# An adaLN block with a ternary feed-forward: a front in halves of two sequences, an earlier value product, and another order in the last group

**Trace summary.** One profiled execution on the slowest core, in us unless ns is written; L12 is line 12 of the kernel. 1 busy time (PEld: TensorE's weight loads), 2 busy tenths in 40 slices (PEclk: granted clock), 3 DMA queues, 4 the chain that ended last, 5 costly groups with the idle time before them and its releaser, 6 DMA issues.

```text
span 359.3 us, 5896 instructions
## 1 busy us (share of the span) xinstructions
PE 345.5 (96%) x1962; PEld 294.5 (82%) x1962; DVE 227.0 (63%) x387; ACT 221.8 (62%) x560; POOL 149.7 (42%) x138
## 2 busy tenths in 40 slices
PE   8899999999999999999999999999759999999995
PEld 7788888888888889888888888888648888788875
DVE  5776756645455655346646435677875876667796
ACT  2663376567567656756674765577358745965593
POOL 2671339547346845734773761576251100000000
PEclk9999999999999999999999999999989999999999
DMA  6943003100302110210300030001000000000002
GB/s 178 368 163 117 3 0 117 60 3 2 115 2 69 48 58 0 73 44 0 117 0 0 0 117 0 0 0 61 1 0 2 0 2 0 0 2 1 0 32 88
DMA packets 12323, 16.53 MB, mean 46 GB/s; under 512 B 705, under 2 KB 8977, under 8 KB 12305
## 3 DMA queue, kind: packets, MB, share of 16 engines
q1 hardware_dynamic: 12160, 16.17, 13.7%
q10 hardware_dynamic: 144, 0.13, 0.1%
HBM read 15.25 MB, written 1.05 MB: 45 GB/s over the span
## 4 chain that ended last, share of the span: by engine, by line
PE 68%; issue 20%; DVE 7%; ACT 2%; POOL 1%; DMA 1%; POOLq 0%; ACTq 0%; DVEq 0%
PE bank L1180 16%; PE bank L1182 15%; PE bank L1181 15%; PE bank L1264 8%; PE bank L1247 7%; PE bank L1253 3%; DVE yT L908 1%; DVE raw_qk L793 1%; DMA xt<-in_x_dram 1%; DVE stats L771 1%; PE bank L1380 1%; POOL rstd L375 1%; DVE o_lo L898 1%; PE bank L1401 1%; ACT o_hi L516 1%
## 5 line engine op out<-in xcount | busy, mean ns | idle before, releaser
L380 POOL TENSOR_TENSOR prob<-prob,rinv 128x512 f32<-128x512 f32 x32 | 37.2, 1163 | 54.3 <-DVE rinv L977 53.8
L555 ACT ACTIVATE prob<-bank,negmax 128x128 f32<-128x128 f32 x128 | 45.4, 366 | 20.3 <-DVE negmax L962 20.3
L516 ACT ACTIVATE o_hi<-bank,bias 128x512 fp32r<-128x512 f32 x32 | 22.0, 688 | 30.1 <-PE bank L1264 29.7
L1264 PEld LDWEIGHTS bank<-probT,vals 128*128 128x128 f32 x256 | 33.6, 192 | 3.5 <-issue 0.6
L898 DVE SCALAR_TENSOR_TENSOR o_lo<-bank,bias,o_hi 128x512 fp32r<-128x512 f32 x32 | 23.8, 745 | 18.7 <-ACT o_hi L516 18.7
L1264 PE MATMUL bank<-probT,vals 128*128 128x128 f32 x256 | 34.0, 276 | 0.3 <-ACT vals L521 0.2
L346 POOL TENSOR_TENSOR wqk_lo<-raw_qk,wqk_hi 128x512 fp32r<-128x512 f32 x16 | 21.2, 1326 | 19.6 <-ACT wqk_hi L477 16.5
L472 POOL TENSOR_TENSOR xr<-raw_qk,xt 128x256 f32<-128x256 f32 x1 | 0.7, 722 | 68.7 <-ACT raw_qk L758 68.7
L962 DVE TENSOR_REDUCE negmax<-bank 128x4 f32<-128x512 f32 x32 | 21.8, 681 | 9.3 <-PE bank L1247 9.3
L1180 PE MATMUL bank<-o_hi,wo_hi 128*128 128x512 f32 x64 | 25.9, 405 | 0.3 <-DVE o_lo L898 0.3
L1180 PE MATMUL bank<-wv_hi,x_hi 128*128 128x512 f32 x62 | 26.1, 420 | 0.0
(11 more groups left out here) (211 smaller groups left out, 982.7 us busy)
## 6 DMA issues: line engine op xcount, KB each, us to landing
raw_qk<-in_L_cond_qkv_w_dram SPq DMA_DIRECT2D x6, 512.0 KB, 4.6
raw_v<-in_L_cond_qkv_w_dram SPq DMA_DIRECT2D x4, 512.0 KB, 4.1
raw_o<-in_L_cond_out_w_dram SPq DMA_DIRECT2D x4, 512.0 KB, 3.6
xt<-in_x_dram SPq DMA_DIRECT2D x2, 512.0 KB, 4.4
xr<-in_L_cond_ada_w_dram SPq DMA_DIRECT2D x1, 1024.0 KB, 8.7
raw_w<-in_L_cond_ffn_w_dram SPq DMA_DIRECT2D x2, 512.0 KB, 7.5
t_raw<-in_L_ffn_W_fc_dram SPq DMA_DIRECT2D x4, 256.0 KB, 3.7
t_raw<-in_L_ffn_W_proj_dram SPq DMA_DIRECT2D x4, 256.0 KB, 3.9
```

The lines of the kernel that those rows point to most:

```text
L380: nc.gpsimd.tensor_tensor(e, e, rinv[:, j % 2, :].unsqueeze(2).broadcast_to([P, SQ, P]), ALU.mult).then_inc(norm_done, 1)
L516: nc.scalar.activation(hi, psum, ACT.Identity, bias=bias[:, bass.ds(at, 1)]).then_inc(hi_sem, 1)
L555: e = nc.scalar.activation(prob[:, j % 2, s, :], bank[BS][:, s * P:(s + 1) * P], ACT.Exp, bias=negmax[:, j % 2, s:s + 1], accum_out=rowsum ...
L1264: m = nc.tensor.matmul(bank[BO][:, s * P:(s + 1) * P], vals[:, b, h], probT[:, s, :], start=True, stop=True)
```

**Starting point.**

| | before |
|---|---|
| time, median of 3 runs | 361.0 us (360.92 to 361.19) |
| time of the profiled execution | 361.12 us |
| its span | 359.3 us |
| PE busy | 345.5 us, 96% |
| PEld busy | 294.5 us, 82% |
| DVE busy | 227.0 us, 63% |
| ACT busy | 221.8 us, 62% |
| POOL busy | 149.7 us, 42% |
| mean of a PE matmul 128x512 at L1181 (output product) | 397 ns |
| mean granted TensorE clock | 0.995 |

**Computes.**

```python
# x: (8, 128, 256) f32, cond: (8, 256); D = 256, 16 heads of 128
ada = (cond @ ada_w + ada_b)[:, None, :]
shift1, scale1, gate1, shift2, scale2, gate2 = jnp.split(ada, 6, axis=-1)
x1 = _ln(x) * (1.0 + scale1) + shift1
q, k, v = split_heads(x1 @ qkv_w + qkv_b)
attn = softmax(q @ k.T * 128 ** -0.5)                 # per sequence and head
x = x + gate1 * ((attn @ v) @ out_w + out_b)
x2 = _ln(x) * (1.0 + scale2) + shift2
y = x + gate2 * (gelu(x2 @ ffn_w1 + ffn_b1) @ ffn_w2 + ffn_b2)
w1, w2 = _ternary_weight(W_fc), _ternary_weight(W_proj)   # groups of 64 values: round(w / mean|w|), clipped to -1..1, times the mean
h = jnp.square(jax.nn.relu(y @ w1.T))
return x_in + y_ffn                                    # y_ffn = rms_norm(h) @ w2.T, x_in the input x
```

**Change tried.**

- **Front.** The first four sequences come in two transfers of two, and statistics, reciprocal root and normalisation run in two halves. The one that is added to both scales goes into the bias before the products instead of into the sums after them. Two small loads are issued by ScalarE; the second four sequences are loaded after the rest of the first q and k weights. The counts of identity transposes that TensorE works through between its first steps change from 14, 12, 16 to 9, 14, 13. The first query takes its products with the remainder of the weights later. GpSimd no longer waits for the normalisation ahead of its first weight remainder.
- **Pair units.** The value product and p7 come ahead of p5.
- **Last group.** Ternary scale, comparisons, signs and values come one to three units earlier (signs j = 3 instead of 5, values 4 instead of 7; the cast in every group in unit 1 instead of 2). The parts of w2 are made in units 2, 2, 6 and 7. Statistics of the first quad are taken in one piece in unit 6 and the normalisation precedes the reciprocal of the row sums in unit 7. TensorE transposes the normalised quad first, and the value product of the last unit follows the first feed-forward product.

```diff
@@ sync
-            sp.dma_start(xt[:, 0:SQ, :], x[0:SQ].rearrange("b t d -> t b d")).then_inc(x_in[0], 16)
-            sp.dma_start(crow, cond).then_inc(cond_in, 16)
-            sp.dma_start(arow, ada_b.rearrange("(n p) -> n p", p=P)).then_inc(arow_in, 16)
+            for h in range(2):
+                s = slice(h * SQ // 2, (h + 1) * SQ // 2)
+                sp.dma_start(xt[:, s, :], x[s].rearrange("b t d -> t b d")).then_inc(x0_in[h], 16)
...
-            sp.dma_start(xt[:, SQ:B, :], x[SQ:B].rearrange("b t d -> t b d")).then_inc(x_in[1], 16)
             for s in range(2):
                 sp.dma_start(raw_qk[:, s * KD:(s + 1) * KD, P:HG * P], qkv_v[0, s][:, :, P:HG * P]).then_inc(wqk_in, 16)
+            sp.dma_start(xt[:, SQ:B, :], x[SQ:B].rearrange("b t d -> t b d")).then_inc(x1_in, 16)
@@ gpsimd
+            def rstd_half(h):
+                s = slice(h * SQ // 2, (h + 1) * SQ // 2)
+                pool.wait_ge(mv0_done, h + 1)
+                nc.gpsimd.tensor_scalar(var_eps[:, s], mv[:, s, 1], LN_EPS, 1.0, ALU.add, ALU.mult).then_inc(ve0_done, 1)
...
+                nc.gpsimd.tensor_tensor(rstd[:, s], var_eps[:, s], neg_half[:, 0:SQ // 2], ALU.pow).then_inc(rstd0_done, 1)
...
                 if j == 2:
+                    if last:
+                        w2_lo_part(0)
+                        w2_lo_part(1)
                     wo_lo_part(1, 2 * G + 2)
                 if last:
+                    if j == 3:
+                        ternary_signs(G)
+                    if j == 4:
+                        ternary_values(G)
                     if j in W1_AT:
                         w1_lo_part(W1_AT[j])
-                    if j == 5:
-                        ternary_signs(G)
                     if j == 6:
+                        w2_lo_part(2)
                         rstd_of(2)
                     if j == 7:
-                        ternary_values(G)
-                    for n in {3: (0,), 4: (1,), 7: (2, 3)}.get(j, ()):
-                        w2_lo_part(n)
+                        pool.wait_ge(xn_done, 3)
+                        w2_lo_part(3)
                     return
...
-            rstd_of(0)
-            pool.wait_ge(xn_done, 1)
+            rstd_half(0)
+            rstd_half(1)
             wqk_lo_part(0, 1)
@@ scalar
+            modulate(2, SHIFT2, SCALE2, bank[0:2])
+            keep_p(NU - 1)
+
             act.wait_ge(half_set, 1)
             nc.scalar.activation(scratch[:, :], neg_half[:, :], ACT.Gelu)
-            keep_p(NU - 1)
-            modulate(2, SHIFT2, SCALE2, bank[0:2])
-            o_hi_part(NG - 1, UG - 1)
             w2_hi_part(3)
@@ vector
-                if last and j == UG - 1:
-                    stats_of(2, xr, range(2, SQ))
...
+                if last and j == UG - 1:
+                    normalise(2, xr)
                 dve.wait_ge(exp_done, i + 1)
                 nc.vector.reciprocal(rinv[:, j % 2, :], rowsum[:, j % 2, :]).then_inc(rinv_done, 1)
...
-                    stats_of(2, xr, range(2))
-                if last and j == UG - 1:
-                    normalise(2, xr)
+                    stats_of(2, xr)
...
-            dve.wait_ge(x_in[0], 16)
-            stats_of(0, xt)
-            normalise(0, xt)
+            stats_half(0)
+            stats_half(1)
+            normalise_half(0)
+            dve.wait_ge(small_cp, 2)
+            scales = bias[:, SCALE1:SCALE1 + NA].rearrange("p (a c) -> p a c", a=2)[:, :, 0:KD]
+            nc.vector.tensor_scalar(scales, scales, 1.0, None, ALU.add).then_inc(scale_bias, 1)
+            normalise_half(1)
...
-                dve.wait_ge(ada_sum, n + 1)
-                nc.vector.tensor_scalar(ada[:, s0:s0 + KD, :], ada[:, s0:s0 + KD, :], 1.0, None, ALU.add).then_inc(ada_ready, 1)
...
-            o_lo_part(NG - 1, UG - 2)
-            modulate(2, SHIFT2, SCALE2, bank[0:2])
-            o_lo_part(NG - 1, UG - 1)
+            modulate(2, SHIFT2, SCALE2, bank[0:2], between=lambda: o_lo_part(NG - 1, UG - 2))
@@ tensor, pair_unit
                 pair_p6(g, a)
+                pv(*before(G, j, 1))
+                pair_p7(g, a)
                 pair_p5(g, a)
                 out_half(*before(G, j, 2), 0)
-                pair_p7(g, a)
-                pv(*before(G, j, 1))
                 pair_p4(g, a)
@@ tensor, last_unit
                 if j == UG - 1:
+                    transpose_x(2, bank[0:2])
                     pe.wait_ge(exp_done, NU)
                     transpose_xr(0, (bank[BO + 1], bank[BS]))
                     transpose_p(i, j % 2)
-                    transpose_x(2, bank[0:2])
@@ tensor
-            keep_awake(14)
+            keep_awake(9)
...
-            keep_awake(12)
+            keep_awake(14)
...
-            keep_awake(16)
+            keep_awake(13)
...
             out_product(NG - 1, UG - 2)
-            pv(NG - 1, UG - 1)
...
                     first_ffn1()
+                    pv(NG - 1, UG - 1)
```

More of the change, by code:

```diff
@@ L172, in adaln_block @@
             sem(n) for n in ("cond_in", "arow_in", "bias_in", "ada1_in", "ada2_in"))
-        x_in = [sem(f"x{n}_in") for n in range(NQ)]
+        x0_in, x1_in = [sem("x0a_in"), sem("x0b_in")], sem("x1_in")
+        st0_done, mv0_done, ve0_done, rstd0_done = (sem(n) for n in ("st0_done", "mv0_done", "ve0_done", "rstd0_done"))
+        scale_bias = sem("scale_bias")
         wqk0_in = sem("wqk0_in")
@@ L179, in adaln_block @@
         small_t, small_cp = sem("small_t"), sem("small_cp")
-        ada_mm, ada_ready, ada_sum = sem("ada_mm"), sem("ada_ready"), sem("ada_sum")
+        ada_mm, ada_ready = sem("ada_mm"), sem("ada_ready")
         st_done, mv_done, ve_done, rstd_done, xn_done, xt_done = (
@@ L237, in adaln_block @@
         W1_AT = {2: 0, 3: 1, 4: 2, 5: 3}
-        W2_AT = {3: 0, 4: 1, 6: 2, 7: 3}
         ON_SCALAR = (3, 5)
@@ L286, in _ @@
         def _(sp):
-            sp.dma_start(xt[:, 0:SQ, :], x[0:SQ].rearrange("b t d -> t b d")).then_inc(x_in[0], 16)
-            sp.dma_start(crow, cond).then_inc(cond_in, 16)
-            sp.dma_start(arow, ada_b.rearrange("(n p) -> n p", p=P)).then_inc(arow_in, 16)
+            for h in range(2):
+                s = slice(h * SQ // 2, (h + 1) * SQ // 2)
+                sp.dma_start(xt[:, s, :], x[s].rearrange("b t d -> t b d")).then_inc(x0_in[h], 16)
             sp.dma_start(ada_w1, ada_w[:, 0:2 * D].rearrange("(k p) n -> p k n", p=P)).then_inc(ada1_in, 16)
-            sp.wait_ge(x_in[0], 16)
+            sp.wait_ge(x0_in[1], 16)
             for s in range(2):
@@ L369, in rstd_of @@
                 s = slice(e * SQ, (e + 1) * SQ)
-                pool.wait_ge(mv_done, e + 1)
+                pool.wait_ge(mv_done, e)
                 nc.gpsimd.tensor_scalar(var_eps[:, s], mv[:, s, 1], LN_EPS, 1.0, ALU.add, ALU.mult).then_inc(ve_done, 1)
-                if e == 0:
+                pool.wait_ge(ve_done, e)
+                nc.gpsimd.tensor_tensor(rstd[:, s], var_eps[:, s], neg_half[:, :], ALU.pow).then_inc(rstd_done, 1)
+            def rstd_half(h):
+                s = slice(h * SQ // 2, (h + 1) * SQ // 2)
+                pool.wait_ge(mv0_done, h + 1)
+                nc.gpsimd.tensor_scalar(var_eps[:, s], mv[:, s, 1], LN_EPS, 1.0, ALU.add, ALU.mult).then_inc(ve0_done, 1)
+                if h == 0:
                     pool.wait_ge(half_set, 1)
-                pool.wait_ge(ve_done, e + 1)
-                nc.gpsimd.tensor_tensor(rstd[:, s], var_eps[:, s], neg_half[:, :], ALU.pow).then_inc(rstd_done, 1)
+                pool.wait_ge(ve0_done, h + 1)
+                nc.gpsimd.tensor_tensor(rstd[:, s], var_eps[:, s], neg_half[:, 0:SQ // 2], ALU.pow).then_inc(rstd0_done, 1)
             def normalise(i, j):
@@ L571, in copy_xrT, with w1_hi_part @@
                 m.then_inc(xrT_done, 1)
+            def w1_hi_part(n):
+                act.wait_ge(w1_in, 16)
+                hi_part(w1_hi[:, n * TQ:(n + 1) * TQ], raw_w1[:, n * TQ:(n + 1) * TQ], w1_h)
             def w2_hi_part(n):
@@ L575, in w2_hi_part, with cast_ternary @@
                 hi_part(w2_hi[:, n * TQ:(n + 1) * TQ], raw_w2[:, n % 2 * TQ:(n % 2 + 1) * TQ], w2_h)
+            def cast_ternary(loaded):
+                act.wait_ge(tern_in, loaded)
+                nc.scalar.activation(t_bf[:, :], t_raw[:, :, :].rearrange("p a b -> p (a b)"), ACT.Copy).then_inc(t_cast, 1)
             def keep_p(i):
@@ L597, in unit @@
                     keep_k0(HG - 1, 7)
+                    w2_hi_part(0)
+                    w2_hi_part(1)
                 if pair_unit:
@@ L602, in unit @@
                     keep_v(b, v_count(G, b), src)
+                if last and j == 5:
+                    w1_hi_part(W1_AT[j])
+                if last and j == 6:
+                    w2_hi_part(2)
                 o_hi_part(*before(G, j))
@@ L614, in unit @@
                     wo_hi_part(0, 16 * G + 16)
+                    cast_ternary(32 * G + 32)
                 if j == 2:
@@ L618, in unit @@
                         wqk_hi_part(0, 32 * G + 64)
```

(82 more changed lines are left out.)

**After the run.** New time over old: 0.9752, so faster.

The changed kernel takes 351.75 us (median of 4 runs, 351.62 to 352.21) against 360.96 us for the kernel before in the same comparison: a ratio of 0.9752, 95% interval 0.9733 to 0.9771, or 9.2 us less. The forecast was 354.5 us with a range from 351.8 to 358.0; the measured time lies at its lower end, 0.05 us under it. The profiled execution of after took 352.21 us, with a span of 350.4 us against 359.3.

The account below looks back on a forecast made before the run. TensorE was taken to bound the kernel (busy 96% of the span), leaving only idle stretches to win. Gains 3.0 + 1.8 + 1.4 + 1.1 = 7.3 us, less 0.8: 361.0 - 7.3 + 0.8 = 354.5 us, range 351.8 to 358.0.

Parts of the forecast that it names:

- The normalisation and the clock: Passage to the feed-forward: TensorE's 3.0 us wait for the normalised half of x2 almost goes; ending half-clock products gives 1.4 us.
- The 0.8 us taken off for o_lo: Estimated loss: the product of o_lo must come between the modulation steps and leaves TensorE a short gap.
- The gate: Last group: VectorE's gating of yT falls from 3.68 to about 1.4 us; almost all of TensorE's 1.8 us wait goes.
- The loop: Value product ahead of the fifth pair product fills a small gap before the fourth, but may wait for probT; counted zero.
- The feared wait of the value product for the transposed probabilities: In the loop, the value product, moved ahead of the fifth pair product, may itself wait for probT.
- the strongest way to a slower kernel: Value product waits for probT, or seventh product for its copy: 0.8 us in 12 pair units, 9.6 us; slower chance 0.04.
- The front: At the start, the 1.26 us addition of one to the scales leaves the way to the first modulated x: about 1.1 us.

**Why the prediction was right in direction and short in size.**

**The main cause.** In the kernel before VectorE's normalisation of the first quad of x2 and its gating of the attention output, which both read and write SBUF alone, stood still while GpSimd worked on SBUF beside them: the longest normalising operation took 1.98 us beside an instruction of 1.94, the longest gating operation 2.61 us beside one of 2.57. TensorE waited 3.0 us and 1.8 us for them and then ran some 3 us at half rate (granted clock 0.52 from 267 to 270 us). The change ends both. From the last row maximum to the end it saves 4.65 us and from unit 6 to unit 7 another 1.92 us. With only VectorE's order changed (statistics in one piece, normalisation ahead of the reciprocal) the kernel took 356.45 us, 4.8 us under before, and its last stretch was as short as that of the whole change, 96.03 us. So 4.8 of the 9.2 us come of that order alone.

**The normalisation and the clock (3.0 + 1.4 us forecast): right, and larger.** The wait of 3.0 us went, and the products that had taken 0.63 us take 0.39; the stretch at half clock was worth 1.1 us in the kernel with VectorE's order alone. Another 0.7 us, which the forecast did not have, came from the transposes of the last probabilities, which no longer wait for GpSimd. The 0.8 us taken off for o_lo, the remainder of the attention output, appears as a wait of that size. But the kernel with VectorE's order alone, which does not have that wait, needs the same 96.03 us; what makes up for it is not shown.

**The gate (1.8 us forecast): right**, 1.92 us measured; the gate itself went from 3.68 to 1.28 us. With VectorE's order alone it kept its 3.68 us and TensorE its wait.

**What brings them: the forecast gave it to the wrong part.** It named the moves of ternary signs, ternary values and w2 remainders on GpSimd, and the order of the engines only after them. On the kernel before those moves do help, 356.63 us with them alone. With the rest of the change present they are worth nothing measurable: put back, the kernel takes 352.08 us at a ratio of 0.9744 to the kernel before, against 0.9752 for the whole change. There are two remedies for one collision. Once the normalisation precedes the reciprocal of the row sums, and GpSimd's next step is the scaling that waits for that reciprocal, the two cannot lie side by side. At the gate, ScalarE makes the last part of w1 earlier, and with GpSimd's old program the signs are nearly 2 us earlier against the gate; that this is what keeps TensorE's wait away there is read from the timelines, not tested alone. The moves even cost something: units 2 to 6 of the last group became 0.34 us longer, of which 0.22 us went away when the moves were undone.

**The loop (0 forecast): the step that failed.** The forecast saw "a small gap before the fourth" product, but counted it as zero, since the value product might wait itself. With only the value product and the seventh pair product moved ahead of the fifth the kernel took 359.19 us, 2.3 us under before. The profile before had the size in one line: the weight loads of the fourth product waited 12 times for ScalarE's copy of the seventh's result, 2.7 us in all, and with the new order that line is gone. The rows that the forecast rests on are waits of the matmuls, which show no such wait, because the modelled end of the previous matmul covers the gap. The feared wait of the value product for the transposed probabilities did not come; the strongest way to a slower kernel, 0.8 us in each of 12 units, had no row behind it.

**The front (1.1 us forecast): 0.5 us in the profiled execution.** The addition to the scales left the path as foreseen. But its 1.26 us seem to have been mostly the same collision once more: it ran beside a GpSimd instruction of 1.28 us, and the same addition took 0.17 us later on in that kernel.

```profile
9.08 1.28 POOL L346 TENSOR_TENSOR wqk_lo<-raw_qk,wqk_hi 128x512 fp32r<-128x512 f32 x1 [1.57 <-DVE prob L793]
...
40.26 0.17 DVE L1014 TENSOR_SCALAR ada<-ada 128x16 f32<-128x16 f32 x1
```

In the changed kernel, after 9 identity transposes and a break of 0.33 us TensorE's next 14 ran at 0.2 us each, and the modulation products ended at 9.3 us instead of 8.5. With 14 transposes first, and the same break, they ran at 0.11 us, and the first query came 0.77 us earlier; yet the median time was 351.83 us as against 351.75. Another profiled execution with 9 transposes first had its query as early, at 11.09 us, so the rate varies between executions of one front. The 1.1 us may be reached in some executions; the runs do not settle it.

The sum by stretches of the profiled executions is 0.50 + 2.17 - 0.34 + 1.92 + 4.65 = 8.90 us. The forecast had 6.5. The loop gave 2.2 us that it did not have; gate and last stretch gave 1.2 us more than forecast, and the front 0.6 and units 2 to 6 0.3 us less, which partly cancel. Together they put the measured time at the lower end of the range.

**The collision, made anew.** With GpSimd's ternary values moved in the changed kernel to where they start as the normalisation starts, one normalising operation, from SBUF to SBUF, took 1.93 us instead of 0.40 beside their 1.90 us, TensorE waited 0.9 us for it, and the last stretch grew by 1.2 us. VectorE's modulation, the same kind of operation but reading PSUM, took 1.37 us for four beside a GpSimd instruction and the same 1.37 us without one. The page "SBUF — State Buffer" of the Trainium skill (Who interferes with whom) says that VectorE and GpSimd share one port pair, that VectorE operations with two SBUF inputs and those in some fast modes, which this operation (tensor_scalar) can enter, contend for it, and that the second to issue "fully blocks". The trace agrees: 1.93 us beside 1.90.

**What to carry to other kernels.**

When a VectorE step over SBUF is on the critical path, look at what GpSimd does in the same microseconds, and place the step ahead of the result that GpSimd's next instruction waits for: the order then keeps them apart. It does so only if nothing else stands first in GpSimd's list, for with the ternary values put there the normalisation was held up in its new place too. Test two remedies for one wait apart and together before crediting either; here GpSimd's moves gained 3.5 us and VectorE's order 4.65 us of the last stretch each by itself, and both together 4.65 us. And read the waits of the weight loads as well as those of the matmuls: 0.2 us in each of 12 passes, hidden behind a modelled end, was a quarter of this gain.

**What the runs showed of the hardware that was not expected.**

GpSimd is held up as well. In unit 3 of the last group VectorE's ternary comparison, with two inputs in SBUF, started first, and the scaling of the probabilities, whose median over 32 is 1.04 us, took 1.93. After:

```profile
233.34 1.19 DVE L984 SCALAR_TENSOR_TENSOR t_dn<-t_bf,t_thr 128x1024 bf16<-128x1024 bf16 x1
...
233.50 1.93 POOL L388 TENSOR_TENSOR prob<-prob,rinv 128x512 f32<-128x512 f32 x1 [1.25 <-DVE rinv L1018]
```

The moment at which TensorE comes to its full rate in the front is not fixed by the program. With one and the same front (9 transposes first) the 14 identity transposes took 3.25 us in two profiled executions and 2.68 us in a third, and the first row maximum came at 17.71, 17.52 and 16.92 us. The column of the granted clock reads 1.00 in this stretch in all of them, and only the durations of the transposes show the lower rate. The page "TensorE: Matmul & The Clock Gate" of the Trainium skill (What's actually happening) says that the throttled state is the default, that "activity releases the throttle", and that the point of the transition varies from run to run; the traces agree.
